# Attention and mixture-of-experts block: the looped slot schedule against one unrolled plan with grouped TensorE passes

### What is the reference?

```python
mod = (_silu(L0_c) @ L0_wmod).reshape(L0_c.shape[0], 6, 1, -1)
sa, ca, ga, sb, cb, gb = (mod[:, 0], mod[:, 1], mod[:, 2], mod[:, 3], mod[:, 4], mod[:, 5])
h = _layernorm(x, axis=-1) * (1 + ca) + sa
x = x + ga * attention(h)       # 16 heads of 16 features, softmax over 512 keys
h = _layernorm(x, axis=-1) * (1 + cb) + sb
x = x + gb * ffn(h)             # exact gelu; 2 shared experts + 16 routed ones, each 256 -> 128 -> 256,
                                # a token's gates are zero but for its top 4 of the softmax of h @ router_w.T
```

### Which lines change?

The order of the work is now one list, `PLAN`, over all 39 slots and a head, and every engine walks through it without a loop. In it:

- Maxima and exponentials come in pairs of units. The first part of a slot has 8 steps, and a step is its down products, then two max matmuls, then two exp matmuls. No maxima are put between the up products.
- Where the experts have not begun (slots below `LIGHT`), up to 12 of the 16 maxima of group g+2 are computed in slot g already, and 8 exponentials of the next group stand beside pv (2 elsewhere).
- The pv product takes one of three PSUM banks of VectorE's ring and holds it until it is copied out; the bank of its own is gone.
- `act` is a ring over all experts, so the ups need not wait for a whole set of downs. The gate loads wait for the gating multiplies instead of the low parts.
- The first layer norm has its own buffer `rows1`, the gates theirs, and its h, q and k steps come 4 to 2 slots ahead of their batch; the router's steps stand apart in the list.

```diff
-NO_MAX = {0: (3, 5, 8), 1: (0, 11, 12), 2: (0, 10), 3: (0, 15)}
-def slot_order(s):
-    out = []
-    maxima = [("max", (s + 1) * U + u) if s < 3 else ("max0", u) for u in range(U)]
-    downs = [("down", d) for d in range(TT * SETS[DOWN_SET[s]], TT * SETS[DOWN_SET[s] + 1])]
-    ups = [("up", c) for c in range(*SETS[UP_SET[s]:UP_SET[s] + 2])]
-    for u in range(U):
-        out += EXTRAS.get((s, u), [])
-        if u not in NO_MAX[s]:
-            out.append(maxima.pop(0))
-        if u >= EARLY:
-            out.append(("exp", s * U + u))
-        left = U - 1 - u
-        while downs and len(downs) * (U - 1) > left * TT * SETLEN:
-            out.append(downs.pop(0))
...
-NV, NRB = 2, 3
+NV, NRB = 3, 3
...
+BESIDE = [("stats1", 0, -5, 3), ("rows1", 0, -5, 9), ("x_pre", 0, -6, 9), ("mod_pre", 0, -6, 9),
+          ("h1T", 0, -4, 1), ("h1T", 1, -4, 1),
+          ("qk", 0, -4, 15), ("qk", 1, -3, 3), ("qk", 2, -3, 15), ("qk", 3, -2, 3),
+          ("v", 0, -1, 6), ("v", 1, -1, 10),
...
+LIGHT, TURN = 6, 2
+AHEAD = {g: 12 if g + 1 < LIGHT else 0 for g in range(FIRST, NG + 7)}
+EARLY = {g: 8 if g + 1 < LIGHT else 2 for g in range(FIRST, NG + 7)}
...
+def slot(g, extra):
+    out = []
+    light = g < LIGHT
+    maxima = pairs(group("max", g + 1)[AHEAD.get(g - 1, 0):])
+    ahead = pairs(group("max", g + 2)[:AHEAD[g]])
+    exps, early = pairs(group("exp", g)[EARLY.get(g - 1, 0):]), pairs(group("exp", g + 1)[:EARLY[g]])
+    turn = [("maxT", (g + 1) % G, (g + 1) // G)] if g + 1 < NG else []
+    downs = [("down", n, b) for b in range(B) for k in range(4) if 4 * b + 7 + k == g
+             for n in range(TT * SETS[k], TT * SETS[k + 1])]
+    ups = [(c, b) for b in range(B) for k in range(4) if 4 * b + 6 + k == g for c in range(SETS[k], SETS[k + 1])]
+    if light:
+        maxima += [turn] + ahead[:-2]
+        ahead, turn = ahead[-2:], []
+    for u, (m, e, d) in enumerate(zip(spread([maxima], 8), spread([exps], 8), spread([downs], 8))):
+        out += extra(g, 2 * u)
+        out += d
+        out += sum(m, [])
+        out += sum(e, [])
+        out += extra(g, 2 * u + 1)
+    for j, (c, b) in enumerate(ups):
+        out += extra(g, U + j)
+        if j == TURN:
+            out += turn
+            turn = []
+        out.append(("up", c, b))
+        if j >= 1:
+            out += [("gated", c - 1, b), ("act_hi", c - 1, b)]
...
+    for kc in range(TT):
+        if early and kc != 1:
+            out += early.pop(0)
+        if ahead and kc:
+            out += ahead.pop(0)
+        if 0 <= g < NG:
+            out.append(("pv", g % G * TT + kc, g // G))
+    if 0 <= g < NG:
+        out.append(("oraw", g % G, g // G))
...
-        OB = ctx.enter_context(nc.psum_tensor("pv_bank", [P, S], F32))
...
-            for i in (-1, 0, 1, 2):
-                body(i, i % 2)
-            with eng.Fori(0, 2) as j:
-                body(j * 2 + 3, 1)
-                body(j * 2 + 4, 0)
-            for i in (7, 8, 9):
-                body(i, i % 2)
```

More of the change, by code:

```diff
@@ L108 @@
-ORDER = [(s, item) for s in range(G) for item in slot_order(s)]
-V_KINDS = ("max", "max0", "maxT", "maxT0", "oT", "wo", "v", "logit", "gateT")
-R_KINDS = ("exp", "exp0", "onT", "h1T", "qk", "h2T", "up")
-NV, NRB = 2, 3
+SETLEN = 5
+NG = B * G
+V_KINDS = ("max", "maxT", "oT", "wo", "v", "logit", "gateT")
+R_KINDS = ("exp", "onT", "h1T", "qk", "h2T", "up")
+F_KINDS = ("onT", "h1T", "qk", "h2T")
+NV, NRB = 3, 3
 PER = {"max": 64, "maxT": 4, "exp": 64, "oT": 4, "onT": 2, "wo": 2, "v": 2, "logit": 1, "gateT": 1,
@@ new lines, with act_slot, group @@
+FIRST = -1
+MOVED = {("qk", 2, 1): (1, 6), ("qk", 3, 1): (1, 11), ("qk_out", 2, 1): (1, 7), ("qk_out", 3, 1): (1, 12),
+         ("qk_in", 2, 1): (1, 14), ("qk_in", 3, 1): (1, 15)}
+LIGHT, TURN = 6, 2
+AHEAD = {g: 12 if g + 1 < LIGHT else 0 for g in range(FIRST, NG + 7)}
+EARLY = {g: 8 if g + 1 < LIGHT else 2 for g in range(FIRST, NG + 7)}
+def act_slot(b, c):
+    return (NEX * b + c) % SETLEN
+def group(kind, g):
+    return [(kind, g % G * U + u, g // G) for u in range(U)] if 0 <= g < NG else []
@@ new lines, in spread, with pairs @@
+def spread(parts, steps):
+    return [[item for part in parts for item in part[len(part) * k // steps:len(part) * (k + 1) // steps]]
+            for k in range(steps)]
+def pairs(items):
+    return [items[k:k + 2] for k in range(0, len(items), 2)]
+def slot(g, extra):
[25 more added lines that the diff above has]
+            out += [("gated", c - 1, b), ("act_hi", c - 1, b)]
+    out += turn
+    for j in range(len(ups), 8):
+        out += extra(g, U + j)
+    if ups:
+        out += [("gated", c, b), ("act_hi", c, b)]
+    for kc in range(TT):
[7 more added lines that the diff above has]
+        out.append(("oraw", g % G, g // G))
+    out += sum(early + ahead, [])
+    return out
@@ new lines, in plan @@
+def plan():
+    found = {}
+    for kind, n, at, usual in BESIDE:
+        for b in range(B):
+            g, place = MOVED.get((kind, n, b), (at + 4 * b, usual))
+            if g < FIRST or (kind, n, b) in HEAD:
+                assert b < 2
+                continue
+            found.setdefault((g, place), []).append((kind, n, b))
+    for n, (g, u) in enumerate([(0, 3), (0, 7), (0, 11), (2, 11), (3, 9)]):
+        found.setdefault((g, u), []).append(("wsplit", n + 3, 0))
+    out = list(HEAD)
+    for n in (6, 7):
+        found.setdefault((0, 0), []).append(("stage", n, 0))
+    for g in range(FIRST, NG + 7):
+        out += slot(g, lambda g, u: found.pop((g, u), []))
+    assert not found, found
+    return out
@@ new lines @@
+PLAN = plan()
+def ring(kinds, banks):
+    found, order, held, user = {}, list(range(banks)), [], {}
+    for item in PLAN:
+        values = kinds is V_KINDS and item[0] == "pv" and item[1] % TT == 0
+        if item[0] in kinds or values:
+            n = [n for n in order if n not in held][0]
+            found[item] = n, user.get(n)
+            user[n] = item
+            order.remove(n)
+            order.append(n)
+            held += [n] * values
+        if item[0] == "oraw" and kinds is V_KINDS:
+            n = held.pop()
+            order.remove(n)
+            order.append(n)
@@ L142, in ring @@
     return found
 RINGS = {**ring(V_KINDS, NV), **ring(R_KINDS, NRB)}
[L148 to L154, removed]
+F_RING = ring(F_KINDS, 2)
 def wait(eng, sem, per, b, k):
@@ L285, in block_kernel, with wait_bank, wait_f @@
         s_aug0, s_aug1 = sem("first_score_operand_constants"), sem("other_operand_constants")
[L287 to L291, removed]
         block = ctx.enter_context(nc.Block())
         def bank(item):
[L296 to L305, removed]
-                    wait(eng, taken[kind], PER[kind], b, n + 1)
-                    return
-        def iterations(eng, body):
-            for i in (-1, 0, 1, 2):
-                body(i, i % 2)
-            with eng.Fori(0, 2) as j:
-                body(j * 2 + 3, 1)
-                body(j * 2 + 4, 0)
-            for i in (7, 8, 9):
-                body(i, i % 2)
[L320 to L329, removed]
+            return (RB if item[0] in R_KINDS else VB)[RINGS[item][0]]
+        def wait_bank(eng, item):
+            if RINGS[item][1]:
+                kind, n, b = RINGS[item][1]
+                if kind == "pv":
+                    wait(eng, taken["pv"], G, b, n // TT + 1)
+                else:
+                    wait(eng, taken[kind], PER[kind], b, n + 1)
+        def wait_f(eng, item):
+            if F_RING[item][1]:
+                kind, n, b = F_RING[item][1]
+                wait(eng, made_lo[kind], PER[kind], b, n + 1)
         @block.sync
@@ L359, in _ @@
             sp.wait_ge(s_aug1, 2 + 2 * TT)
-            def body(i, par):
-                b = i + 1
-                if is_at(i, 0):
+            for kind, n, b in PLAN:
+                qa, ka = q_aug[b % 2], k_aug[b % 2]
+                if kind == "stage":
+                    stage(n)
+                elif kind == "mods":
+                    sp.wait_ge(s_setup_v, 8)
+                    sp.dma_start(tmod_d.rearrange("b p k -> p b k"), tmod_st).then_inc(s_gm_st, 16)
+                    sp.dma_start(gmod_d, gm[2]).then_inc(s_gm_st, 16)
+                elif kind == "x_pre":
+                    wait(sp, s_ln1, 12, b, 0)
+                    sp.dma_start(x_pre[:], x[b].rearrange("(t p) d -> p t d", t=TT)).then_inc(s_xpre, 16)
+                elif kind == "mod_pre":
@@ L364, in body @@
                     sp.wait_ge(s_gm_st, 32)
[L365 to L369, removed]
+                    wait(sp, taken["h1T"], 2, b, 0)
                     sp.dma_start(mod_pre[:], tmod_d[b]).then_inc(s_mpre, 16)
-                if is_at(i, 0):
-                    for n in (6, 7):
-                        stage(n)
@@ L375, in store_gates @@
[L375 to L387, removed]
@@ new lines, in _ @@
+                elif kind == "qk_out":
+                    if n == 0:
+                        wait(sp, s_aug, 16 * 14, b, 0)
```

(220 more changed lines are left out.)

635 lines of the change are left out of this document (162 added, 473 removed), and 8 rows, old and new, of tables (BESIDE, EXTRAS).

### What did one profiled run look like?

One profiled execution on the slowest core, in us unless ns is written; L12 is line 12 of the kernel. 1 busy time (PEld: TensorE's weight loads), 2 busy tenths in 40 slices (PEclk: granted clock), 3 DMA queues, 4 the chain that ended last, 5 costly groups with the idle time before them and its releaser, 6 DMA issues.

```text
span 1054.3 us, 17394 instructions
## 1 busy us (share of the span) xinstructions
PE 944.9 (90%) x5928; PEld 423.4 (40%) x5928; DVE 680.8 (65%) x1315; ACT 630.9 (60%) x1033; POOL 380.2 (36%) x325
## 2 busy tenths in 40 slices
PE   5468887899999999999999899999999999997897
PEld 3112222234444354444434354444444444345564
DVE  5675576766876677676866676676866667724333
ACT  3145553676675758666776657666675757662343
POOL 4331222232432434243434333243434332344354
PEclk9657988899999999999999998999999999999899
DMA  6810600172016210442017200452017100320130
GB/s 208 180 45 29 117 2 0 46 168 101 1 36 170 68 61 11 140 83 101 1 42 191 85 20 1 123 110 101 1 36 195 64 19 1 111 65 37 66 122 21
DMA packets 50428, 78.53 MB, mean 74 GB/s; under 512 B 8216, under 2 KB 44568, under 8 KB 46240
## 3 DMA queue, kind: packets, MB, share of 16 engines
q1 hardware_dynamic: 50336, 77.36, 27.0%
HBM read 64.31 MB, written 12.89 MB: 73 GB/s over the span
## 4 chain that ended last, share of the span: by engine, by line
PE 78%; DVE 9%; ACT 3%; issue 3%; DMA 2%; POOL 2%; SPq 1%; DVEq 0%; POOLq 0%; ACTq 0%
PE scalar_bank L840 21%; PE down_bank L978 20%; PE pv_bank L912 12%; PE vector_bank L889 12%; DVE neg_max L783 5%; PE scalar_bank L889 5%; PE vector_bank L840 4%; PE scalar_bank L923 2%; PE vector_bank L931 2%; ACT probs L591 1%; DVE rows L657 1%; POOL act_lo L547 1%; PE vector_bank L896 1%; DMA probs<-in_router 1%; DVE o_raw L830 1%
## 5 line engine op out<-in xcount | busy, mean ns | idle before, releaser
L783 DVE TENSOR_REDUCE neg_max<-vector_bank 128x1 f16<-128x512 f32 x512 | 339.7, 688 | 140.2 <-PE vector_bank L889 130.4
L591 ACT ACTIVATE probs<-scalar_bank 128x512 f32<-128x512 f32 x512 | 291.1, 603 | 207.4 <-PE scalar_bank L889 204.6
L547 POOL TENSOR_TENSOR act_lo<-gelu,act_hi 128x512 f16<-128x512 f32 x144 | 178.0, 1256 | 202.8 <-ACT act_hi L581 192.9
L889 PE MATMUL vector_bank<-k_aug,q_aug 64*128 64x512 f16 x512 | 193.6, 411 | 40.7 <-DVE neg_max L783 23.3
L889 PE MATMUL scalar_bank<-q_aug,k_aug 64*128 64x512 f16 x512 | 199.4, 404 | 8.4 <-ACT f_ring L564 3.7
L978 PE MATMUL down_bank<-down_hi,act_hi 128*128 128x256 f16 x576 | 163.2, 283 | 0.3
L978 PE MATMUL down_bank<-down_lo,act_hi 128*128 128x256 f16 x576 | 159.6, 277 | 0.0
L978 PE MATMUL down_bank<-down_hi,act_lo 128*128 128x256 f16 x576 | 159.4, 277 | 0.0
L773 DVE TENSOR_TENSOR gelu<-gelu,gates 128x512 f32<-128x512 f32 x128 | 113.1, 903 | 61.8 <-ACT gelu L636 60.1
L912 PE MATMUL pv_bank<-probs,v_aug 128*32 128x512 f32 x1024 | 135.0, 639 | 0.0
L636 ACT ACTIVATE gelu<-scalar_bank 128x512 f32<-128x512 f32 x144 | 85.2, 597 | 78.5 <-PE scalar_bank L840 56.4
(11 more groups left out here) (122 smaller groups left out, 1107.9 us busy)
## 6 DMA issues: line engine op xcount, KB each, us to landing
gates<-gates_by_expert SPq DMA_DIRECT2D x32, 1024.0 KB, 5.1
q_aug<-q_parts SPq DMA_DIRECT2D x48, 128.0 KB, 3.9
k_aug<-k_parts SPq DMA_DIRECT2D x48, 128.0 KB, 7.5
x_pre<-in_x SPq DMA_DIRECT2D x8, 512.0 KB, 6.4
x_post<-in_x SPq DMA_DIRECT2D x8, 512.0 KB, 4.1
out<-x_post SPq DMA_DIRECT2D x8, 512.0 KB, 3.2
gates<-in_w_up SPq DMA_DIRECT2D x4, 576.0 KB, 11.7
gates<-in_w_down SPq DMA_DIRECT2D x4, 576.0 KB, 5.4
```

Of the source, the lines that this page charges most:

```text
L547: pool.tensor_tensor(act[1][:, c, :], gelu[:, n % NGELU, :], act[0][:, c, :], ALU.subtract).then_inc(s_elo, 1)
L591: scalar.activation(probs[:, n % U, :], src[:], ACT.Exp, scale=SCALE).then_inc(taken[kind], 1)
L783: dve.tensor_reduce(neg_max[:, (u // 2) % TT, at:at + 1], src[:], AX.X, ALU.max, negate=True).then_inc(done, 1)
L889: pe.matmul(dst[:], st[at:at + 64, pair, t * P:(t + 1) * P], mo[at:at + 64, pair, :], start=True, stop=True).then_inc(sig, 1)
```

### What were the times without the change?

| | before |
|---|---|
| time, median of 3 | 1054.28 us (1052.84 to 1055.86) |
| profiled execution, its own time | 1056.11 us |
| its span | 1054.3 us |
| mean granted TensorE clock | 0.945 |
| PE busy | 944.9 us (90%) |
| DVE busy | 680.8 us (65%) |
| ACT busy | 630.9 us (60%) |
| POOL busy | 380.2 us (36%) |
| PE's share of the chain that ended last | 78% |

### What was expected?

The prediction took TensorE to bound the steady stretch, busy 98.71 of 100 us, partly with mode changes. Savings of 36 + 15 + 5 + 5 = 61 us gave 993 us, range 960 to 1028.

### Faster or slower?

New time over old: 0.9429, so faster.

| | before | after |
|---|---|---|
| median | 1053.56 us (1052.21 to 1055.86, 4 runs) | 994.5 us (992.75 to 995.65, 4 runs) |
| ratio after / before | | 0.9429, 95% interval 0.9403 to 0.9454 |
| span of the profiled execution | 1054.3 us | 991.0 us |
| mean granted clock | 0.945 | 0.951 |
| first to last copy of a pv product (31 slots) | 863.8 us | 804.1 us |

A forecast was written before the change was run, and what follows sets the result against it.

The forecast's parts named there:

- A visit to 64-row mode: Score matmuls between down products: one visit takes 0.42 us, 0.21 us of it for entering and leaving the mode.
- About 20 visits before, 9 or 10 after: Full slots: pairs of maxima and exponentials share visits, saving 2.1 us a slot, some 55 us over 26 slots.
- A third is lost to waits on VectorE: Full slots: a third of the grouping's some 55 us is taken off for waits on VectorE, leaving 36 us.
- Light slots: Slots before the experts begin: maxima a slot ahead and the third bank should give 15 us of some 155.
- The loop, 5 us: The loop's stretch, 93.13 us busy at clock 0.95 against 98.71 at 1.00, should give back 5 us.
- The last slots, 5 us: End of the kernel: the ring of activations should give 5 us.
- The way to the other side: Full slots' first part: VectorE falls behind, TensorE stops 3 us a slot, light slots give nothing, near 1075 us; slower 0.06.

### Why the forecast time was close, though several of its terms missed

The kernel went from 1053.6 to 994.5 us; 993 us were forecast. The main cause is not one part but two that need each other: score matmuls grouped two and two, so that TensorE enters and leaves its 64-row mode 9 times a slot (a quarter of a batch) instead of 17, and a third PSUM bank for VectorE's products, without which the groups wait. The number of banks is unchanged: the product of probabilities and values (pv) gave up its own bank and shares the three. Undoing the grouping alone gave 1019.7 us, undoing the bank alone 1044.4 us, undoing both 1041.2 us. Taken in the order in which each part can work, the 59 us are: the loop unrolled about 8 us (1045.8 us when that alone was done to the old kernel), the rest of the plan about 5 us (to 1041.2), the third bank 21.5 us (to 1019.7), the grouping 25 us (to 994.5). The first two figures compare different kernels and are rough; the last two change one thing each.

- **A visit to 64-row mode costs 0.21 us beyond its products: right.** Single units against pairs, both with three banks, gave 0.19 us a visit (0.72 us of slot length and 0.83 us of idle time for eight visits), or somewhat more, since part of the waits does not show as idle time. The Trainium skill, "TensorEngine Tiling (Array Packing)", section "Key Properties", says that changing the tiling mode drains the engine; the trace agrees, with some 0.1 us on the way in and as much on the way out.
- **About 20 visits before, 9 or 10 after, so 2.1 us a slot: size missed.** Counted in the trace, it was 16.75 against 9, some 1.6 us.
- **A third is lost to waits on VectorE, 36 us left: size missed, and one wait left out.** The grouping was worth 25 us. Two waits took back part of the gain. One is the wait foreseen: over eight steady slots the weight loads of TensorE waited 10.5 us for a maximum with pairs and 5.0 us with single units. The other is a load: the first max matmul of each batch waited for the k operands, 28.9 us in all (20.0 us with single units), because the queue of SyncE issued them behind two gate loads and the next batch's input x. Issuing them 1.7 us earlier made the wait 16.4 us and the kernel 984.6 us.
- **Light slots (those before the experts begin), 15 us, by maxima a slot ahead and the third bank: too large, and most of it by the bank.** At the sixth copy of a pv product, which ends these slots, the new kernel was 6.5 us ahead (197.0 us against 203.6), one slot on 10.0 us, two slots on 3.7 us. Without maxima ahead (and with fewer early exponentials) the sixth copy came at 201.2 us, and the whole time was 997.7 us, 3.2 us more. With the maxima ahead but pv in its own bank, it came at 207.5 us, later than before. The old kernel's wait for maxima of 23.3 us was that of the whole span: 10.9 us of it fell between the first and the sixth copy. The low clock of this part stayed (0.83 before, 0.81 after, from 100 to 200 us).
- **The third bank in the full slots: the term that was left out.** The forecast named it only for the light slots. With single units it gave 21.5 us over the whole kernel: 9.4 us by the sixth pv copy and most of the rest in the full slots, where a slot went from 28.79 to 28.09 us. A side step (an output projection, a transpose, V) takes a bank of the same ring as the maxima, so with two banks it waits for a maximum and the next max matmul waits too. The weight loads show both: over eight steady slots the waits that a maximum ended grew from 2.5 to 6.7 us at the max matmuls and from 2.5 to 4.6 us at the side steps with single units, and from 5.3 to 10.8 and from 5.2 to 15.6 us with pairs.
- **The loop, 5 us: too small, right in kind.** Unrolling alone took 8.4 us, 5.4 of them in the slot behind the loop's turn. There VectorE's queue stood still for 2.85 us, and PE ran the next 5 us at a lower mean clock, 0.78. The Trainium skill, "Runtime: NRT & Kernel Launch", section "Instruction fetch mechanics", says that a taken branch out of the fetched pages stalls until the target page has been fetched; the standstill at the turn and its absence in the unrolled kernel agree with that, but no run here shows the fetch itself.
- **The last slots, 5 us by the ring of activations: size right, cause not shown.** From the last pv copy to the end it is 101.1 us instead of 107.3. With the bank and the grouping both undone it is still 102.9 us, so most of it is neither of these. In the rows, one wait of PE for the last layer norm's rows is 5.8 us before and 1.2 us after; the ring was not tried alone.
- **The way to the other side, 3 us of waits a slot behind VectorE and 1075 us, was real in kind.** Pairs put into the old kernel, with its two banks, made it 1074.2 us, 19 us slower. That this is so near 1075 us is chance: weight loads waited 1.35 us a slot more for VectorE, not 3 us, and the mean clock from 300 to 700 us was also lower, 0.96 against 0.99. Pairs with two banks in the new plan took 1044.4 us; the third bank is what the new kernel has against these waits.

So the forecast's 61 us and the measured 59 agree by luck, because misses cancel: 36 us for a grouping worth 25 and 15 us in the light slots for 6.5 to 10 are too much; nothing for the bank in the full slots and 5 us for a loop worth 8 are too little.

### What carries over to other kernels?

When an engine is "98% busy", look at the starts of its instructions and not at the busy time: the gaps at each change of array mode, and short waits for a bank, lie under the record of the matmul before and are booked as busy. The waits of the weight loads show the second kind. Grouping instructions by mode makes the consumer's work come in bursts, and whether it pays depends on the buffers between the two engines: here pairs with two banks were worth nothing, or minus 19 us in the old kernel, and with three they were worth 25 us. Then look at what each batch's first matmul waits for, and at the order of issue in the DMA queue ahead of it.

### What did the runs show of the hardware that was not expected?

- A short wait for a bank in the middle of a group does not show as idle time of PE, since the record of the matmul before it (0.39 us) runs on over the gap (0.29 us from start to start, instead of both at once). It shows at the weight load, 0.20 us. The kernel with pairs and two banks was 50 us slower than the new one; its slot was 1.58 us longer and its idle time per slot only 0.4 us higher (2.12 against 1.71).
- Short pauses can cost more than they last: in the old kernel with pairs, after 5 us with PE busy 3.14 us, the granted clock was 0.50 for the next 6 us (1.2 GHz), and each down product took 0.21 us instead of 0.11. The new kernel's waits of up to 2.7 us in its steady part left its clock at 1.00.
- In the new kernel the six loads of a k operand, 128 KB each, land 9.5 us (median) after their issue with gate loads of 1 MB beside them; the six of q take 4.7 us.
